# Differential attention: where the next x is transposed on TensorE, and which PSUM bank holds it

### What does this kernel compute?

```
q = (x @ wq.T).reshape(b, t, NH2, HALF)          # x is layer-normed, HALF = 64, NH2 = 4
k = (x @ wk.T).reshape(b, t, NH2, HALF)
v = (x @ wv.T).reshape(b, t, H, 2 * HALF)        # H = 2
q, k = _apply_rope(q, cos, sin), _apply_rope(k, cos, sin)
scores = jnp.einsum('bhtd,bhsd->bhts', q, k) / SCALING
probs = softmax(scores).reshape(b, H, 2, t, t)
diff = probs[:, :, 0] - lam * probs[:, :, 1]
attn = jnp.einsum('bhts,bhsd->bhtd', diff, v)
attn = attn * rsqrt(mean(attn * attn, -1) + EPS) * subln_weight
x = x + attn.transpose(0, 2, 1, 3).reshape(b, t, e) @ wout.T
```

### What was edited?

The transposes of the next x move on TensorE from between scores and weighing to between the transposes of the attention output and the scores. They get the other half of the bank of the transposed attention output, and v has a bank of its own; the eight banks are allotted in another order. Transposes now wait for the copies out of both halves of that bank, and the copy of the attention output waits until both pairs of transposes are done.

```diff
+    qk_ps, v_ps, tx_ps, av_ps = (pb(f"{n}_ps") for n in ("qk", "v", "tx", "av"))
     s_ps = pb("s_ps", (P, 2, 512))
-    qk_ps, vx_ps, qk_t_ps, av_ps, at_ps, y_ps = (pb(f"{n}_ps") for n in ("qk", "vx", "qk_t", "av", "at", "y"))
+    qk_t_ps, y_ps = (pb(f"{n}_ps") for n in ("qk_t", "y"))
+    at_ps, xt_ps = tx_ps[:, 0:D], tx_ps[:, D:2 * D]
...
 # TensorE, slot n
-                    last = pe.matmul(vx_ps[:, 0:D], xn_t[:, c, :], w_v[:, c, :], start=c == 0, stop=c == 1)
+                    last = pe.matmul(v_ps[:, 0:D], xn_t[:, c, :], w_v[:, c, :], start=c == 0, stop=c == 1)
                 last.then_inc(v_full, 1)
             if live(n - 2):
                 pe.wait_ge(attn_ready, n - 1)
                 ge(pe, at_ready, n - 2)
+                if live(n + 1):
+                    pe.wait_ge(xn_t_ready, n + 2)
                 for c in range(2):
                     last = pe.transpose(at_ps[:, c * P:c * P + P], attn[:, c, :], ident[:, :])
                 last.then_inc(at_full, 1)
+            if live(n + 2):
+                pe.wait_ge(xn_ready, n + 3)
+                ge(pe, xn_t_ready, n + 2)
+                for c in range(2):
+                    last = pe.transpose(xt_ps[:, c * P:c * P + P], xn[:, c * P:c * P + P], ident[:, :])
+                last.then_inc(x_full, 1)
             if live(n):
...
-            if live(n + 2):
-                pe.wait_ge(xn_ready, n + 3)
-                ge(pe, v_ready, n + 2)
-                for c in range(2):
-                    last = pe.transpose(vx_ps[:, D + c * P:D + c * P + P], xn[:, c * P:c * P + P], ident[:, :])
-                last.then_inc(x_full, 1)
             if live(n - 1):
...
 # ScalarE, slot n
-                act.activation(v[(n + 1) % 3][:, :], vx_ps[:, 0:D], ACT.Copy).then_inc(v_ready, 1)
+                act.activation(v[(n + 1) % 3][:, :], v_ps[:, 0:D], ACT.Copy).then_inc(v_ready, 1)
...
                 act.wait_ge(at_full, n - 1)
-                act.activation(attn_t[:, :, :].rearrange("p c k -> p (c k)"), at_ps[:, 0:D], ACT.Copy).then_inc(at_ready, 1)
+                if live(n + 2):
+                    act.wait_ge(x_full, n + 3)
+                act.activation(attn_t[:, :, :].rearrange("p c k -> p (c k)"), at_ps, ACT.Copy).then_inc(at_ready, 1)
             if live(n + 2):
                 act.wait_ge(x_full, n + 3)
-                act.activation(xn_t[:, :, :].rearrange("p c k -> p (c k)"), vx_ps[:, D:2 * D], ACT.Copy).then_inc(xn_t_ready, 1)
+                act.activation(xn_t[:, :, :].rearrange("p c k -> p (c k)"), xt_ps, ACT.Copy).then_inc(xn_t_ready, 1)
```

### What did one profiled run look like?

The page is one execution under the profiler, slowest core; times in us unless marked ns, Lnnn a source line. Parts: engine busy times, 40 slices in busy tenths (PEclk is TensorE's granted clock), DMA queues, the critical chain, the costliest instruction groups (busy, mean ns, idle before and its releaser), DMA issues.

```text
span 3471.0 us, 92386 instructions
## 1 busy us (share of the span) xinstructions
PE 3391.7 (98%) x29689; PEld 2485.9 (72%) x29698; DVE 2429.9 (70%) x7409; ACT 1968.9 (57%) x5935; POOL 1634.5 (47%) x3197
## 2 busy tenths in 40 slices
PE   9999999999899999999999999999999999999999
PEld 7777777777666777777777777777775656666655
DVE  5667777777777547888888888888877844444443
ACT  5777777777566546767676766776765511111111
POOL 4666666666566445555555556556545500000000
PEclk9999999999999999999999999999999999999999
DMA  3111111111211231111111111111126620000000
GB/s 95 52 55 54 53 52 52 54 54 52 70 41 60 80 110 52 46 41 47 46 42 44 46 44 45 45 44 43 43 70 150 164 87 18 18 18 21 21 22 9
DMA packets 280323, 187.59 MB, mean 54 GB/s; under 512 B 117165, under 2 KB 277125, under 8 KB 280213
## 3 DMA queue, kind: packets, MB, share of 16 engines
q1 hardware_dynamic: 279925, 185.75, 18.8%
q10 hardware_dynamic: 288, 0.40, 0.1%
HBM read 145.61 MB, written 36.21 MB: 52 GB/s over the span
## 4 chain that ended last, share of the span: by engine, by line
PE 49%; DVE 7%; ACT 3%; issue 2%; DMA 1%; SPq 0%; DVEq 0%; ACTq 0%; POOL 0%; POOLq 0%
PE bank_e L2528 13%; PE bank_e L2505 6%; PE b_ps_a L952 5%; PE a_ps_a L994 5%; PE s_ps_a L959 4%; PE out_ps_a L1073 3%; PE c_ps_a L963 2%; ACT probs_a L1094 2%; PE a_ps_a L963 2%; DVE neg_max_a L1186 2%; PE b_ps_a L1006 2%; PE out_ps_a L1060 1%; PE m_ps_r L2123 1%; DVE qk_cos_a L1260 1%; PE b_ps_a L1019 1%
## 5 line engine op out<-in xcount | busy, mean ns | idle before, releaser
L1094 ACT ACTIVATE probs_a<-s_ps_a,neg_max_a 128x257 f32<-128x257 f32 x1024 | 474.8, 475 | 358.6 <-DVE neg_max_a L1186 358.6
L1137 POOL TENSOR_SCALAR probs_a<-probs_a,gated_a 128x256 f32<-128x256 f32 x1024 | 497.4, 504 | 285.7 <-DVE gated_a L1194 285.7
L1186 DVE TENSOR_REDUCE neg_max_a<-s_ps_a 128x1 f32<-128x257 f32 x1024 | 361.0, 414 | 0.0
L2554 ACT ACTIVATE gate_e<-bank_e 128x512 f32<-128x512 f32 x128 | 76.4, 597 | 493.1 <-PE bank_e L2528 493.0
L518 POOL TENSOR_SCALAR probs_i<-probs_i,inv_sum_i 128x256 f32<-128x256 f32 x512 | 261.8, 524 | 100.0 <-DVE inv_sum_i L669 98.8
L2671 DVE TENSOR_TENSOR hidden_e<-gate_e,bank_e 128x512 f32<-128x512 f32 x128 | 87.3, 687 | 292.5 <-PE bank_e L2528 291.0
L2486 POOL TENSOR_TENSOR inv_std_e<-var_eps_e,half_e 128x4 f32<-128x4 f32 x8 | 8.1, 1010 | 567.4 <-DVE var_eps_e L2568 567.4
L502 ACT ACTIVATE probs_i<-s_ps_i,neg_max_i 128x257 f32<-128x257 f32 x512 | 235.8, 473 | 54.1 <-DVE neg_max_i L744 53.0
L365 PE MATMUL a_ps_i<-w_k_i,ctx_t_i 128*128 128x256 f32 x1024 | 253.6, 391 | 4.9 <-issue 4.9
L994 PE MATMUL a_ps_a<-w_v_a,ctx_t_a 128*128 128x256 f32 x1024 | 256.9, 394 | 0.0
L952 PE MATMUL b_ps_a<-ctx_t_a,w_qk_a 128*128 128x256 f32 x1016 | 253.3, 392 | 0.0
(11 more groups left out here) (365 smaller groups left out, 8008.0 us busy)
## 6 DMA issues: line engine op xcount, KB each, us to landing
ctx_t_i<-in_ctx_t SPq DMA_DIRECT2D x128, 256.0 KB, 2.7
ctx_t_a<-in_ctx_t SPq DMA_DIRECT2D x128, 256.0 KB, 2.7
mask_a<-in_L_xattn_mask SPq DMA_DIRECT2D x512, 4.0 KB, 1.5
v_bd_a<-v_self_a SPq DMA_DIRECT2D x512, 8.0 KB, 1.8
x_tok_i<-in_x SPq DMA_DIRECT2D x32, 128.0 KB, 2.0
x_res_i<-in_x SPq DMA_DIRECT2D x32, 128.0 KB, 2.4
x_after<-y_tok_i SPq DMA_DIRECT2D x32, 128.0 KB, 1.9
x_tok_d<-x_after SPq DMA_DIRECT2D x32, 128.0 KB, 2.2
```

Of the source, the lines that this page charges most:

```text
L1094: act.activation(probs[:, t, :], s_ps[:, g, 0:K], ACT.Exp, bias=neg_max[:, t:t + 1], accum_out=row_sum[:, t:t + 1]).then_inc(exp_done, 1)
L1137: pool.tensor_scalar(probs[:, t, 0:2 * P], probs[:, t, 0:2 * P], gated[:, t:t + 1], 1.0, ALU.mult, ALU.mult).then_inc(probs_ready, 1)
L1186: dve.tensor_reduce(neg_max[:, 4 * f + g:4 * f + g + 1], s_ps[:, g, 0:K], AX.X, ALU.max, negate=True).then_inc(max_ready, 1)
```

### How fast was the old version?

| | |
|---|---|
| time, median of 3 | 3474.04 us |
| profiled execution: its time, its span | 3472.93 us, 3471.0 us |
| TensorE busy in the whole span | 3391.7 us (98%) |
| mean granted TensorE clock | 0.993 |
| differential stage, first to last x copy | 941.8 to 1117.0 us |
| TensorE, VectorE, ScalarE, GpSimd busy in 950 to 1114 us | 158.94, 129.43, 100.37, 109.11 us |

### What did the forecast say?

TensorE's full queue bounds the differential stage, a ring close behind. 28 slots at 0.23 us give 6.4 us, early slots perhaps 0.3: 3474.0 less 6.7 is 3467.3, with some ring loss 3467.6 us; range 3465.5 to 3471.5 us.

### What happened to the run time?

Run time stayed within half a per cent, down by 0.21%.

The changed kernel took 3467.05 us (median of 20 runs, 3463.79 to 3469.27), the kernel before 3474.13 us (median of 20, 3468.09 to 3475.87) in the same measurements. The ratio is 0.9979, with a 95% interval of 0.9973 to 0.9986: faster by 0.21%, some 7 us.

The account below looks back on a forecast made before the run.

Parts of the forecast that it names:

- a second limit: Differential stage: ring from scores through statistics, powers, scaling and q and k copies can't turn faster than about 5.35 us.
- the early slots: First slots of the differential stage, where x no longer waits for v's copy: perhaps 0.3 us gained.
- TensorE sets the pace: Differential stage: TensorE is busy 158.94 of 164 us and bounds the chunk period of 5.62 us.
- The pair of x costs 0.46 us between scores and weighing and 0.21 us among full tiles: TensorE's two x transposes: moving them behind the attention output's pair gains 0.25 us a slot, new period 5.37 us.
- the reserve that the prediction took off: Gain per slot taken as 0.23 us, not 0.25; some loss to the ring moves 3467.3 to 3467.6 us.
- The way to a slower kernel: Later scores and attention output copy delay the q and k copy some 0.2 us; 28 waits make 3480 us; chance 0.05.

### Why was the prediction right, and where it was not?

The prediction was 3467.6 us and 3467.05 was measured. The main cause of the gain: in the middle of the differential stage, where TensorE's queue is full, the two transposes of x cost 0.47 us a chunk between scores and weighing and 0.22 us beside the attention output's pair. Of the 0.25 us saved, about 0.10 was a wait in the bank shared with v and about 0.15 is the cost of the place itself. A chunk took 5.623 us before and 5.377 after, and 27 such slots give 6.64 of the 6.9 us that the stage lost. The nearness of the total has some luck in it: the prediction set aside 0.02 us for each of 28 slots and 0.3 us at the end for a second limit, some 0.8 us in all, which it didn't take, and counted 0.3 us for the early slots, which they didn't win. The forecast of 3467.6 us is 0.18% below the kernel before, 0.21% was measured, and the prediction had given slightly more chance to a change within 0.2% (0.52) than to a gain above it (0.43).

**TensorE sets the pace.** Right. With the two transposes of x back between scores and weighing, in the new banks, the period rose from 5.38 to 5.56 us; no other engine's work had changed.

**The pair of x costs 0.46 us between scores and weighing and 0.21 us among full tiles, a gain of 0.25 us a slot.** The size was right, 0.246 us. The cause was half told. The prediction read the 0.46 us as what the place costs. About 0.10 us of it was x waiting for the copy of v, with which it shared a PSUM bank: with the bank freed and x kept in its old place, x's weights were loaded 0.29 us behind those of the scores in place of 0.39. The other 0.15 to 0.16 us belongs to the place. The pair takes 0.38 us between two small-tile blocks without that wait, and 0.22 us behind another full pair. With one of the two transposes moved back in place of both, the period was 5.56 us all the same, so it is one price per visit, not one per transpose. That its reason is the change of tile shape is inferred: no run put work of another shape in this place. The Trainium skill, on the page "TensorEngine Tiling (Array Packing)", section "Key Properties", says that changing the tiling mode drains TensorE. The trace agrees as far as it shows: the first weight load behind a change of shape starts together with its matmul, within 0.04 us, and between equal shapes it runs 0.11 to 0.22 us ahead.

**The bank.** The prediction gave the new bank no part but in the early slots. It is a condition of the whole change: with the new order in the old banks the kernel took 3486.49 us, 0.38% more than before, at 6.03 us a chunk, since x's turn comes 0.62 us before v's copy lets it go. The Trainium skill's page "PSUM — Partial Sum Buffer", section "Terms", says that TensorE writing and ScalarE reading the same bank and the same quadrant (32 partitions) at once is a collision error. By that rule the wait can't be dropped while v and x, which both fill all 128 partitions, share a bank. No run here tried such an access.

**A second limit, a ring through scores, statistics, powers, scaling and the copy of q and k, at about 5.35 us.** It is there, at nearly this size: with x's transposes left out the period stopped at 5.32 us and the scores waited for that copy. The changed kernel's 5.38 us is TensorE's own sum: from x's pair to the scores it is 0.31 us, as from the attention output's pair to the scores before (0.32). So the reserve that the prediction took off (0.23 for 0.25 us a slot, and 0.3 us more at the end) wasn't needed; over 28 slots 0.246 in place of 0.23 us is 0.45 us.

**The early slots, where x no longer waits for the copy of v, add 0.3 us.** Wrong in the sum, though the wait did go. From the v product ahead of the first scores to those scores it was 5.70 us before and 5.46 after. But from the scores of chunk 0 to those of chunk 1 it was 8.49 us before and 8.76 after. In that slot TensorE waits in both kernels for a copy of x held up behind the set-up of lambda (the factor between the two softmaxes, worked out once), and the next product of q and k starts 3.64 us behind the scores in both; x's pair was hidden in that wait before, and it gains nothing by being done ahead of it (TensorE idles 2.60 us before, 3.29 after). The next pair then stands ahead of the scores of chunk 1, which is 0.22 of the 0.27 us. So what the freed bank won ahead of the first scores went again by the second ones. (The stretch ahead of that v product was 0.3 us longer after, as the first q and k product took 3.68 us in place of 2.76 at the lower clock; with x's transposes back in their old place it took 2.62 us and with x's transposes left out 3.68, in two kernels whose code is the same up to there, so this varies without the change.)

Behind the wait the granted clock falls to 0.50, the lower level, in both: from 955 to 957 us before, so that the q and k product took 3.62 us, and from 953 to 955 after, so that the q and k product took 2.61, the transposes 1.06 and the v product 1.71. Over the whole slot this costs about the same, an estimated 1.6 to 1.7 us against the same distances at full clock.

At the other end of the stage 0.6 us was won (19.2 to 18.6 us from the last full slot's scores to the last y), of which 0.47 is x's last pair no longer between scores and weighing; the 28th slot's share of the gain, which the prediction had counted, lies in it. Start and end together make the 0.3 us that the stage lost beyond the 27 slots. So 28 slots at 0.246 us are the whole 6.9 us, and the early slots added nothing.

**The way to a slower kernel, the q and k copy coming 0.2 us too late in each slot.** It did not come: the copy ended 0.11 us before the scores started, and where the scores do wait for it, with x's transposes left out, they start 0.05 us behind its end. It was near, though, with 0.05 us between TensorE's sum and the ring.

### What carries over to other kernels?

Where TensorE's queue is full, try work of the same tile shape together: here a pair of transposes of 0.21 us of streaming cost 0.38 us between small-tile blocks and 0.22 us beside another pair. Before putting a cost down to a place, look at what ended just before the late instruction starts. Nearness alone doesn't decide, nor does the releaser that the view names: x's weights, loaded 0.11 us behind the end of v's copy, were waiting and the view named nothing, while the scores, 0.11 us behind the end of the copy of q and k, were not, and the view named that copy. What decides is the distance to the instruction ahead on the same engine, compared with a kernel in which the suspected wait is gone. An instruction moved earlier needs a bank whose last reader ends earlier too; and once the queue is shortened, read the next ring, which here allowed 0.05 us more a slot and no more.

### What did the runs show of the hardware?

The weighing is eight matmuls in the code and sixteen in the trace, on tiles of 32 by 32 with 128 columns. They start within 0.57 us (1031.82 to the output projection's 1032.39 in the kernel after), 36 ns each, though four full transposes with 128 columns take 0.43 us, 107 ns each. That fits tiles of one shape that run beside each other; all of them write one bank, the four tiles each in their own 32 partitions.

A visit of TensorE to the full tile shape between two blocks of small tiles cost 0.16 us beyond the transposes themselves: two transposes took 0.38 us there and one 0.27, where each takes 0.11 us among its like.

The granted clock at the end of the stage differs between kernels that do the same there: 1.00 in the changed kernel and 0.50 over the last 5 us with x's transposes back between scores and weighing, in the new banks. The last part, from the last full slot's scores to the last y, then takes 20.5 us in place of 18.6. Leaving x's transposes out won 1.46 us over 27 chunks against the changed kernel, and its last part, with the same fall, took 1.3 us longer (19.9 us). What tips the clock there wasn't tried.
